# A pre-norm transformer layer on one core: the feed-forward's start, buffers and last chunk are rearranged

## The chip, the core and the metric

The kernel runs on one core of one Trainium2 chip. The metric is the device time of one execution in microseconds (us); the median of three runs of the kernel before is 1177.69 us (1175.36 to 1178.67). Engines go by the profile's names: PE is TensorE's matmuls, PEld its weight loads, DVE VectorE, ACT ScalarE, POOL GpSimd, SP the engine that only issues DMAs here.

## The reference, cut to what matters

The input x is 32 sequences of 256 rows with 128 features, float32.

```python
x = x + attn(layernorm(x))
x = x + ffn(layernorm(x))

def attn(x):            # 16 heads of 64
    h = silu(x @ W1.T + b1) @ W2.T + b2
    q, k, v = split(h @ Wg.T + bg)            # by heads
    dots = (q @ k.T) * 64 ** -0.5             # -inf where j >= i + 64
    return (softmax(dots) @ v).merge_heads() @ Wo.T + bo

def ffn(x):
    return gelu(x @ w1 + b1) @ w2 + b2        # 128 -> 512 -> 128, exact gelu
```

## The kernel before

**Groups and pairs.** The rows are worked in 16 groups of two sequences (512 rows). All of x lives in SBUF (`x_all`). In a group there are 8 units, one for each pair of heads (`unit`, u from 0 to 7). A unit does the scores of its pair for both sequences, and, for pairs one, two and three before it, the transposes of the probabilities, the values (`values`, line 600) and the product with Wo (`out_projection`, line 550). So after unit 7 of the last group some work is left over: the values of pairs 6 and 7, the transposes of pair 7's probabilities (slots 14 and 15) and the output products of pairs 5, 6 and 7, then the bias, four transposes and the residual (the task "ty"). The side tasks of the next group stand in a table, `TASKS`.

**Products by parts.** A float32 product is made of three: each operand is split into a high part (rounded to the matmul's type) and a low part (the rest), and hi x hi, lo x hi and hi x lo are summed in PSUM (`split_product`, lines 194 to 196). So each activation costs a cast (the high part) and a subtraction (the low part, `low`, line 991) on other engines.

**Feed-forward.** It runs after attention over the same 16 groups, called chunks here, each of 512 rows. For a chunk: mean and variance (`moments`, DVE), the inverse deviation (`inverse_deviations`, POOL: an addition L343 and a root by power L346), the normalised input (`normal_x`, DVE L1009, four instructions into `xn`), four transposes into a PSUM bank, its high part on ACT (`f_xnt_out`) and low part on DVE. Then four hidden products of three matmuls (`f_hidden`, quarter k into bank k), GELU on ACT with its result in one of four tiles (the profile calls them z, e, v, v), its high part `o_hi` and low part `o_lo`, and four down products that sum in one bank (`f_down`). Last, the bias on ACT (`y`), four transposes (`f_transpose_y`), the residual on DVE (L1207) and a 256 KB store by SP.
The low parts of quarters 0 to 2 are subtracted on DVE after a cast on ACT; both parts of quarter 3 are made by POOL (`f_g_parts`, L486 and L489).

**Order.** Each engine has a queue in program order, written by hand. TensorE's `step(c)` interleaves the down products of chunk c with the hidden products of chunk c+1; ahead of quarter 2 it transposes y of chunk c-1, ahead of quarter 3 the input of chunk c+2. DVE's `step(c)` makes the moments of chunk c+3, low parts 0 and 1, the residual of c-1, the input's low part of c+2, low part 2, and normalises c+3. The steps 2 to 11 are a loop; the first ones and the last four are written out. Between the last unit and step 0 there is a passage (lines 762 to 783 on TensorE, 970 to 982 on ACT, 1225 to 1235 on DVE), in which the leftovers of attention alternate with the hidden products of chunks 0 and 1. Chunk 0's high and low parts are written to `o_hi` and `o_lo`, whose first two quarters the last output products read.

Of the kernel before, what the change touches and what calls it, by code (L numbers as in the profile page):

```python
# [71 lines left out]
def preln_block(nc, x, w1t, w2t, wgt, wot, fw1, fw2, biases, out):  # L72
    ctx = ExitStack()
    with ctx:
# [56 lines left out]

        bank = [ctx.enter_context(nc.psum_tensor(f"bank{i}", [P, 512], F32)) for i in range(8)]
# [5 lines left out]
        f_hid_ps, f_down_ps, f_xt_ps, f_yt_ps = bank[0:4], bank[4:6], bank[6], bank[7]  # L138

# [45 lines left out]
        f_g_pool_hi, f_g_pool = sem("f_g_pool_hi"), sem("f_g_pool")  # L185
# [83 lines left out]
        F_MOMENTS_AT, F_NORMAL_AT = 3, 4  # L269
# [12 lines left out]

        def f_steps(eng, step):
            for c in range(2):
                step(c, c % 2)
            with eng.Fori(1, (GROUPS - 4) // 2) as m:
                for odd in range(2):
                    step(m * 2 + odd, odd)
            for c in range(GROUPS - 4, GROUPS):
                step(c, c % 2, left=min(3, GROUPS - 1 - c))  # L290
# [3 lines left out]
        def _(sp):  # L294
# [32 lines left out]
            with sp.Fori(0, GROUPS) as c:  # L327
                store(c)
            sp.wait_ge(stored, 16 * GROUPS)
# [3 lines left out]
        def _(pool):  # L333
# [51 lines left out]
            def unit(it, u, first, last):  # L385
# [13 lines left out]
                if u == F_MOMENTS_AT and last:  # L399
                    inverse_deviations(0, f_mv, f_rstd_step, f_rstd)  # L400
# [76 lines left out]
            for k in (2, 1):  # L477
                values_parts(GROUPS * PAIRS - k, PAIRS - k)


            def f_g_parts(c):

                k = HCHUNKS - 1
                pool.wait_ge(f_gelu_done, (c + 1) * HCHUNKS)
                pool.sem_inc(pool_passed, 1)
                pool.tensor_scalar(o_hi[:, k, :], g_f32[k], 1.0, 1.0, ALU.mult,  # L486
                                   ALU.mult).then_inc(f_g_pool_hi, 1)
                pool.wait_ge(f_g_pool_hi, c + 1)
                pool.tensor_tensor(o_lo[:, k, :], g_f32[k], o_hi[:, k, :].bitcast(F32),  # L489
                                   ALU.subtract).then_inc(f_g_pool, 1)  # L490
# [7 lines left out]
            inverse_deviations(1, f_mv, f_rstd_step, f_rstd)  # L498
            f_g_parts(0)
# [4 lines left out]
        def _(pe):  # L504
# [112 lines left out]

            def unit(it, u, first, last, held):
# [99 lines left out]
            def f_transpose_x(c):  # L718

                pe.wait_ge(f_xn, c)  # L720
                for b in range(BLOCKS):
                    last = pe.transpose(f_xt_ps[:, b * P:(b + 1) * P], xn[:, b, :], ident[:, :])
                last.then_inc(f_tx, 1)

            def f_hidden(c, odd, k):

                if k == 0:
                    pe.wait_ge(f_xnt, c)
                split_product(pe, f_hid_ps[k][:, :], w_parts(W_F1 + k * P), f_xnt_parts[odd]).then_inc(f_m1, 1)

            def f_down(c, odd, k):
                if k == HCHUNKS - 1:
                    pe.wait_ge(f_g_pool, c + 1)
                else:
                    pe.wait_ge(f_g, c * 3 + k + 1)
                last = split_product(pe, f_down_ps[odd][:, :], w_parts(W_F2 + k * P),
# [51 lines left out]
        def _(act):  # L788
# [191 lines left out]
            for k in range(HCHUNKS - 1):  # L980
                f_g_high(0, k)
# [290 lines left out]
```

## Time and profile before

| | us |
|---|---|
| median of 3 runs | 1177.69 |
| the profiled execution's own time | 1176.08 |
| its span, first to last instruction | 1174.3 |
| TensorE busy in the span | 1155.2 |
| VectorE busy | 911.2 |
| ScalarE busy | 1008.5 |
| GpSimd busy | 839.0 |

Busy time counts an instruction from start to end, and matmuls overlap: the next begins before the one ahead has ended. So for TensorE the distance from start to start tells more than the duration. Attention ends near 1045 us of the span, the feed-forward fills the rest.

### The profile page before, as it was taken

What the parts mean: (1) busy time and instruction counts of PE and PEld (TensorE: products, weight loads), DVE (VectorE), ACT (ScalarE), POOL (GpSimd) and SP (SyncE); (2) the same over time, 40 slices, a digit from 0 to 9 for tenths busy, and PEclk for the clock granted to TensorE, in tenths of its full rate; (3) what the DMA queues carried; (4) which work ended last, traced back from release to release, by engine and by line L of the source; (5) the groups of instructions that cost most, each with busy time, mean ns of one, the idle gap of its engine ahead of it and who ended that gap; (6) DMA issues with size and microseconds to landing.
All of it is one profiled execution on the core that took longest, in us unless ns stands there. A gap on an engine that the chain in (4) does not pass through costs nothing.

```text
span 1174.3 us, 32940 instructions
## 1 busy us (share of the span) xinstructions
PE 1155.2 (98%) x9624; PEld 946.5 (81%) x9624; DVE 911.2 (78%) x3638; ACT 1008.5 (86%) x3045; POOL 839.0 (71%) x1468
## 2 busy tenths in 40 slices
PE   8999999999999999999999999999999999998998
PEld 7778888888888888888888888888888888876776
DVE  6777777777777777777777777777778777857996
ACT  6888888888988888988889888889888888876886
POOL 6787867777777768677777777686777777765653
PEclk9999999999999999999999999999999999999999
DMA  6100000000000000000000000000000000000111
GB/s 185 55 1 3 2 0 0 0 0 0 0 0 0 0 0 0 0 0 0 0 0 0 0 0 0 0 0 0 0 0 0 0 0 1 2 1 16 39 36 54
DMA packets 13107, 11.58 MB, mean 10 GB/s; under 512 B 657, under 2 KB 10385, under 8 KB 13073
## 3 DMA queue, kind: packets, MB, share of 16 engines
q1 hardware_dynamic: 13072, 11.16, 3.2%
q8 instruction: 17, 0.28, 0.1%
q14 instruction: 18, 0.14, 0.0%
HBM read 6.96 MB, written 4.19 MB: 10 GB/s over the span
## 4 chain that ended last, share of the span: by engine, by line
PE 89%; DVE 7%; ACT 2%; issue 1%; POOL 1%; DVEq 0%; POOLq 0%; ACTq 0%
PE bank L614 18%; PE bank L582 17%; PE bank L596 14%; PE bank L194 13%; PE bank L195 11%; PE bank L196 11%; DVE xn L1009 3%; PE bank L593 2%; DVE o_lo L991 1%; ACT work L799 1%; DVE stats L997 1%; DVE x_all L1207 1%; PE bank L521 1%; PE bank L547 1%; PE bank L661 0%
## 5 line engine op out<-in xcount | busy, mean ns | idle before, releaser
L354 POOL TENSOR_SCALAR work<-work,inv_sum 128x192 f32<-128x192 f32 (+1 forms) x1024 | 451.6, 461 | 233.0 <-DVE inv_sum L1030 230.4
L799 ACT ACTIVATE work<-work,row_min 128x192 f32<-128x192 f32 (+1 forms) x1024 | 482.1, 473 | 119.7 <-DVE row_min L1021 119.7
L1021 DVE CUSTOM_DVE_ANT_0 work<-bank,mask 128x192 f32<-128x192 f32 (+1 forms) x1024 | 333.4, 387 | 140.2 <-PE bank L582 138.4
L614 PE MATMUL bank<-work,v 128*64 128x256 f32 (+1 forms) x2048 | 222.9, 360 | 1.0 <-ACT work L829 1.0
L596 PE MATMUL bank<-ident,work 128*128 128x128 f32 x1536 | 216.5, 272 | 0.0
L596 PEld LDWEIGHTS bank<-ident,work 128*128 128x128 f32 x1536 | 183.5, 140 | 17.3 <-issue 0.3
L799 ACT ACTIVATION_READ_ACCUMULATOR work<-work,row_min 128x1 f32 x1024 | 194.2, 190 | 0.0
L614 PEld LDWEIGHTS bank<-work,v 128*64 128x64 f32 x2048 | 136.3, 137 | 61.2 <-issue 2.4
L365 POOL TENSOR_TENSOR o_lo<-o_f,o_hi 128x512 fp32r<-128x512 f32 x128 | 165.5, 1293 | 10.7
L582 PE MATMUL bank<-k_hi,q_hi 64*128 64x192 f32 (+1 forms) x1024 | 158.3, 304 | 2.1 <-DVE q_lo L992 0.7
L582 PE MATMUL bank<-k_lo,q_hi 64*128 64x192 f32 (+1 forms) x1024 | 144.3, 276 | 0.0
L992 DVE SCALAR_TENSOR_TENSOR k_lo<-bank,bias,k_hi 128x512 fp32r<-128x512 f32 (+1 forms) x129 | 95.6, 741 | 62.7 <-ACT k_hi L790 62.7
L582 PE MATMUL bank<-k_hi,q_lo 64*128 64x192 f32 (+1 forms) x1024 | 144.1, 276 | 0.0
L1067 DVE COPY work<-bank 128x384 f32<-128x384 f32 x256 | 140.3, 548 | 1.4 <-PE bank L596 1.4
L582 PEld LDWEIGHTS bank<-k_hi,q_hi 64*128 64x128 f32 x1024 | 98.7, 187 | 28.7 <-issue 14.3
L829 ACT COPY work<-bank 128x384 f32<-128x384 f32 x256 | 119.1, 465 | 0.0
L194 PE MATMUL bank<-h_hi,w_hi 128*128 128x512 f32 x254 | 113.3, 446 | 0.0
L195 PE MATMUL bank<-h_lo,w_hi 128*128 128x512 f32 x254 | 100.4, 395 | 0.0
L196 PE MATMUL bank<-h_hi,w_lo 128*128 128x512 f32 x254 | 100.1, 394 | 0.0
L582 PEld LDWEIGHTS bank<-k_lo,q_hi 64*128 64x128 f32 x1024 | 99.2, 188 | 0.0
L582 PEld LDWEIGHTS bank<-k_hi,q_lo 64*128 64x128 f32 x1024 | 98.9, 188 | 0.0
L992 DVE SCALAR_TENSOR_TENSOR q_lo<-bank,bias_q,q_hi 128x512 fp32r<-128x512 f32 (+1 forms) x129 | 95.3, 739 | 0.0
(147 smaller groups left out, 2348.7 us busy)
## 6 DMA issues: line engine op xcount, KB each, us to landing
out<-x_all SPq DMA_DIRECT2D x16, 256.0 KB, 2.3
x_all<-in_wgt SPq DMA_DIRECT2D x2, 448.0 KB, 4.7
x_all<-in_wgt SPq DMA_DIRECT2D x2, 256.0 KB, 4.5
late_raw<-in_wot SPq DMA_DIRECT2D x1, 512.0 KB, 6.2
late_raw<-in_fw SPq DMA_DIRECT2D x2, 256.0 KB, 6.7
x_all<-in_x SPq DMA_DIRECT2D x2, 128.0 KB, 2.3
x_all<-in_x SPq DMA_DIRECT2D x1, 256.0 KB, 6.4
x_all<-in_wgt SPq DMA_DIRECT2D x2, 64.0 KB, 2.0
```

What stands on the lines that cost most here:

```text
L194: eng.matmul(out_ap, w[0], a[0], start=first, stop=False)
L195: eng.matmul(out_ap, w[0], a[1], start=False, stop=False)
L196: return eng.matmul(out_ap, w[1], a[0], start=False, stop=last)
L354: last = pool.tensor_scalar(a, a, inv_sum[:, s % 4, 2 * hd + i:2 * hd + i + 1], 1.0, ALU.mult, ALU.mult)
L365: pool.tensor_tensor(o_lo[:, p % 2, :], o_f32[:, :], o_hi[:, p % 2, :].bitcast(F32), ALU.subtract).then_inc(o_ready, 1)
L582: last = pe.matmul(dst, q[head, queries], own, start=n == 0, stop=n == 2)
L596: last = pe.transpose(s_ps[b][hd][:, SEQ * n + P * i:SEQ * n + P * (i + 1)], own[:, at:at + P], ident[:, :])
L614: last = pe.matmul(dst, v[:, 2 * b + j, head:head + HEAD_DIM], src, start=j == 0, stop=j == 1)
L799: last = act.activation(a, a, ACT.Exp, bias=row_min[:, s % 4, n:n + 1], scale=-1.0, accum_out=row_sum[:, s % 4, n:n + 1])
L992: return dve.scalar_tensor_tensor(out=dst, in0=src, scalar=bias[:, col:col + 1] if isinstance(col, int) else col, in1=hi.bitcast(F32), op0 ...
L1021: last = dve.tensor_tensor_reduce(out=probs[:, s % 4, PROBS_OFF[hd][i]:PROBS_OFF[hd][i] + KEYS[i]], in0=s_ps[s % 2][hd][:, M_OFF[i]:M_OFF[ ...
L1067: dve.tensor_copy(probs_t[:, b, 1, P:], s_ps[b][1][:, P:])
```

## The change

- Chunk 0's feed-forward begins directly behind the last unit: its hidden products go to banks 7, 6, 0 and 1 and its down products to bank 7, where before they used the banks of every chunk. The input of chunk 1 is transposed within the last unit, and its moments, as those of chunk 2, are taken in units 3 and 6.
- The first two quarters of chunk 0's activations get other tiles (`h_hi`, `h_lo`, `hs_hi`, `hs_lo`).
- POOL's part in quarter 3 goes: ACT casts all four quarters and DVE subtracts all four.
- Input c+3 is normalised in step c after the transposes of c+2, and the moments are taken one chunk further ahead (c+4).
- TensorE transposes the input of c+2 ahead of quarter 2 and y of c-1 ahead of quarter 3; y of chunk c is evacuated within step c.
- The last chunk's down products are made in two halves of 256 rows, each with its own evacuation, transposes, residual and store.

The diff, cut: functions that only moved to another place are left out.

```diff
+        f_parts = [(o_hi[:, k, :], o_lo[:, k, :]) for k in range(HCHUNKS)]
+        f_first_parts = [(h_hi[:, :], h_lo[:, :]), (hs_hi[:, :], hs_lo[:, :])] + f_parts[2:]
+        f_first_hid_ps, f_first_down_ps, last_ty_ps = (bank[7], bank[6], bank[0], bank[1]), bank[7], o_ps
+        f_last_down_ps, f_last_yt_ps = (bank[5], bank[0]), (bank[7], bank[6])
...
-        F_MOMENTS_AT, F_NORMAL_AT = 3, 4
+        F_MOMENTS_AT, F_NORMAL_AT = (3, 6), 4
...
         def f_steps(eng, step):
-            for c in range(2):
-                step(c, c % 2)
+            step(1, 1)
...
@@ sync: the last chunk's store
+            for b in range(2):
+                c, blocks = GROUPS - 1, slice((GROUPS - 1) * BLOCKS + 2 * b, (GROUPS - 1) * BLOCKS + 2 * b + 2)
+                sp.wait_ge(f_out, c + 1 + b)
...
@@ gpsimd
-            for k in (2, 1):
-                values_parts(GROUPS * PAIRS - k, PAIRS - k)
-            def step(c, odd, left=3):
-                if left >= 3:
-                    inverse_deviations(c + 2, f_mv, f_rstd_step, f_rstd)
-                if left:
-                    f_g_parts(c + 1)
+            values_parts(GROUPS * PAIRS - 2, PAIRS - 2)
+            inverse_deviations(2, f_mv, f_rstd_step, f_rstd)
+            values_parts(GROUPS * PAIRS - 1, PAIRS - 1)
+            def step(c, odd, left=GROUPS):
+                if left >= 4:
+                    inverse_deviations(c + 3, f_mv, f_rstd_step, f_rstd)
...
@@ tensor
+            def step(c, odd, left=GROUPS):
+                for k in range(HCHUNKS):
+                    if k == 2 and left >= 2:
+                        f_transpose_x(c + 2)
+                    if k == 3:
+                        f_transpose_y(c - 1)
+                    if left:
+                        f_down(c, odd, k)
+                        f_hidden(c + 1, 1 - odd, k)
+                    else:
+                        f_last_down(c, k)
+            def f_last_down(c, k):
+                pe.wait_ge(f_g, c * HCHUNKS + k + 1)
+                w, (hi, lo) = w_parts(W_F2 + k * P), parts(c, k)
+                for b in range(2):
+                    last = split_product(pe, f_last_down_ps[b][:, 0:SEQ], w, (hi[:, seq(b)], lo[:, seq(b)]),
+                                         first=k == 0, last=k == HCHUNKS - 1)
...
@@ tensor, unit: behind the values
+                if last and u == PAIRS - 1:
+                    f_transpose_x(1)
...
@@ tensor, the passage (the old one is printed above)
+            pe.wait_ge(wf_ready, 2)
+            f_hidden(0, 0, 0)
+            pe.wait_ge(f_xnt, 1)
+            f_hidden(0, 0, 1)
             values(end, PAIRS - 2, False)
             out_projection(end, PAIRS - 3, False)
+            for b in range(2):
+                transposes(end, SLOTS - 2 + b, False)
             for hd in range(2):
                 pe.wait_ge(pt_ready[hd], (end + 1) * SLOTS - 1)
+                f_hidden(0, 0, 2 + hd)
+            values(end, PAIRS - 1, False)
             out_projection(end, PAIRS - 2, False)
             for k in range(2):
+                f_down(0, 0, k)
+                pe.wait_ge(f_gelu_done, 3 + k)
                 f_hidden(1, 1, k)
             out_projection(end, PAIRS - 1, False)
+            f_down(0, 0, 2)
+            f_transpose_x(2)
+            f_hidden(1, 1, 2)
+            do(("ty", end, 0), last_ty_ps)
+            f_down(0, 0, 3)
+            f_hidden(1, 1, 3)
+            pe.wait_ge(x1_ready, GROUPS)
             f_steps(pe, step)
+            for b in range(2):
+                f_last_transpose_y(GROUPS - 1, b)
...
@@ scalar
+            def step(c, odd, left=GROUPS):
+                for k in range(HCHUNKS):
+                    if k == 3 and left:
+                        f_y_out(c, odd)
+                    if left:
+                        f_gelu(c + 1, k)
+                    if k == 1 and left >= 2:
+                        f_xnt_out(c + 2, odd)
+                    if left:
+                        f_g_high(c + 1, k)
...
+            f_gelu(0, 0)
+            f_gelu(0, 1)
             values_out(pairs - 2, PAIRS - 2, False)
+            for b in range(2):
+                probs_t_out(n - 2 + b, b)
+            f_g_high(0, 0)
+            f_g_high(0, 1)
             f_gelu(0, 2)
+            f_gelu(0, 3)
             values_out(pairs - 1, PAIRS - 1, False)
+            f_g_high(0, 2)
+            f_gelu(1, 0)
+            f_g_high(0, 3)
+            f_gelu(1, 1)
             projection_out(GROUPS - 1)
+            f_g_high(1, 0)
+            f_g_high(1, 1)
+            f_xnt_out(2, 0)
+            f_gelu(1, 2)
+            f_g_high(1, 2)
+            f_y_out(0, 0)
+            f_gelu(1, 3)
+            f_g_high(1, 3)
             f_steps(act, step)
...
@@ scalar and vector, unit 7 of the last group: f_xnt_out(1, 1) ahead of the second slot's
@@ exponentials (scalar) and between the two probs_t_out (vector); vector, unit 6:
+                if u == F_MOMENTS_AT[1] and last:
+                    dve.wait_ge(f_xn, 1)
+                    moments(2, 1, f_stats, f_mv)
...
@@ vector
+            def step(c, odd, left=GROUPS):
+                if left:
+                    f_g_out(c + 1, 0)
+                if left >= 2:
+                    f_xnt_out(c + 2, odd)
+                if left:
+                    f_g_out(c + 1, 1)
+                if left >= 3:
+                    normal_x(c + 3, c + 2, f_rstd, f_xn)
+                if left:
+                    f_g_out(c + 1, 2)
+                if left >= 4:
+                    dve.wait_ge(f_xn, c + 3)
+                    moments(c + 4, c + 3, f_stats, f_mv)
+                if left:
+                    f_g_out(c + 1, 3)
+                f_residual(c - 1)
...
             normal_x(2, 1, f_rstd, f_xn)
+            dve.wait_ge(f_xn, 2)
+            moments(3, 2, f_stats, f_mv)
+            for b in range(2):
+                probs_t_out(n - 2 + b, b)
+            for k in range(HCHUNKS):
+                f_g_out(0, k)
+            f_g_out(1, 0)
+            evacuate(("ty", GROUPS - 1, 0), last_ty_ps)
+            f_xnt_out(2, 0)
+            f_g_out(1, 1)
+            normal_x(3, 2, f_rstd, f_xn)
+            f_g_out(1, 2)
+            dve.wait_ge(f_xn, 3)
+            moments(4, 3, f_stats, f_mv)
+            f_g_out(1, 3)
...
+            for b in range(2):
+                f_last_residual(GROUPS - 1, b)
```

## Rows read from the trace of the kernel before

**Rows 1.** The page's chain that ended last, by engine.
```profile
PE 89%; DVE 7%; ACT 2%; issue 1%; POOL 1%; DVEq 0%; POOLq 0%; ACTq 0%
```
**Rows 2.** Busy by stretches: PE, PEld, DVE, ACT, POOL, clock, DMA share, GB/s.
```profile
1060.00:1077.00 17.00, 13.65 (x58) 10.38 (x59) 13.48 (x35) 11.51 (x20) 6.44 (x9) 0.90 0.00 0
...
1100.00:1160.00 60.00, 59.29 (x285) 46.21 (x284) 56.96 (x144) 49.29 (x81) 33.68 (x33) 1.00 0.13 38
```
**Rows 3.** Timeline of PE in the passage: start, duration, line, [idle before <- releaser].
```profile
1044.68 0.40 PE L196 MATMUL bank<-o_hi,w_lo 128*128 128x512 f32 x1
1046.12 1.73 PE L614 MATMUL bank<-work,v 128*64 128x256 f32 x16 [1.04 <-ACT work L829]
...
1058.95 0.50 PE L194 MATMUL bank<-o_hi,w_hi 128*128 128x512 f32 x1 [1.36 <-POOL o_lo L365]
...
1063.53 0.77 PE L194 MATMUL bank<-o_hi,w_hi 128*128 128x512 f32 x1 [2.18 <-DVE o_lo L991]
...
1070.12 0.50 PE L194 MATMUL bank<-o_hi,w_hi 128*128 128x512 f32 x1 [0.24 <-DVE o_lo L991]
```
**Rows 4.** Timeline of PE in a regular step.
```profile
1100.91 0.60 PE L746 MATMUL bank<-ident,y 128*128 128x128 f32 x4
1101.26 0.48 PE L194 MATMUL bank<-o_hi,w_hi 128*128 128x512 f32 x1
1101.58 0.39 PE L195 MATMUL bank<-o_lo,w_hi 128*128 128x512 f32 x1
...
1105.04 0.40 PE L196 MATMUL bank<-o_hi,w_lo 128*128 128x512 f32 x1
1105.54 0.50 PE L194 MATMUL bank<-s_hi,w_hi 128*128 128x512 f32 x1
```
**Rows 5.** Timeline of DVE in that step, and POOL's subtraction of o_lo beside it.
```profile
1106.00 2.38 DVE L1009 TENSOR_SCALAR xn<-x_all,mean_var,rstd 128x128 f32 x4
1108.55 0.87 DVE L997 BATCH_NORM_STATS2 stats<-x_all 128x6 f32 x4 [0.16 <-DVE xn L1009]
1109.86 0.66 DVE L991 TENSOR_TENSOR o_lo<-z,o_hi 128x512 fp32r<-128x512 f32 x1
...
1106.65 1.40 POOL L489 TENSOR_TENSOR o_lo<-v,o_hi 128x512 fp32r<-128x512 f32 x1
```
**Rows 6.** Timeline of PE and ACT at steps 13 to 15, and the page's row on stores.
```profile
1152.41 0.40 PE L194 MATMUL bank<-o_hi,w_hi 128*128 128x512 f32 x1
...
1165.14 0.40 PE L194 MATMUL bank<-o_hi,w_hi 128*128 128x512 f32 x1
...
1169.27 0.69 ACT L790 ACTIVATE y<-bank,bias 128x512 f32<-128x512 f32 x1 [2.66 <-PE bank L196]
...
out<-x_all SPq DMA_DIRECT2D x16, 256.0 KB, 2.3
```
**Rows 7.** xn in the attention part, and all of line 1009: ns min/median/max, first, last.
```profile
1019.88 1.32 DVE L1009 TENSOR_SCALAR xn<-x_all,mean_var,rstd 128x128 f32<-128x128 f32 x4
...
L1009 DVE TENSOR_SCALAR xn<-x_all,mean_var,rstd x124: 317/359/1469, 28.4 to 1154.8; 128x128 f32 x96, 128x128 f32<-128x128 f32 x28
```
**Rows 8.** Timeline of ACT: a GELU and the cast of its result.
```profile
1099.71 0.69 ACT L931 ACTIVATE z<-bank,bias 128x512 f32<-128x512 f32 x1 [0.50 <-PE bank L196]
1100.43 0.62 ACT L937 CAST o_hi<-z 128x512 fp32r<-128x512 f32 x1
```
**Rows 9.** Timeline of DVE in unit 6 of the last group.
```profile
1036.47 0.75 DVE L992 SCALAR_TENSOR_TENSOR k_lo<-bank,bias,k_hi 128x512 fp32r<-128x512 f32 x1 [0.84 <-ACT k_hi L790]
```
**Rows 10.** Timelines of POOL and DVE at the start, and line 346 over the span.
```profile
5.40 0.71 POOL L424 TENSOR_TENSOR rstd<-var_eps,minus_half 128x2 f32<-128x2 f32 x1 [0.38 <-DVE var_eps L1132]
...
5.64 0.42 DVE L991 TENSOR_TENSOR w_lo<-work,w_hi 128x256 fp32r<-128x256 f32 x1
6.72 0.42 DVE L991 TENSOR_TENSOR xnt_lo<-bank,xnt_hi 128x256 fp32r<-128x256 f32 x1
...
L346 POOL TENSOR_TENSOR rstd<-var_eps,minus_half x31: 1018/1019/1344, 23.2 to 1151.5; 128x4 f32<-128x4 f32 x31
```

More of the change, by code:

```diff
@@ L289, in f_steps @@
             for c in range(GROUPS - 4, GROUPS):
-                step(c, c % 2, left=min(3, GROUPS - 1 - c))
+                step(c, c % 2, left=GROUPS - 1 - c)
         @block.sync
@@ L398, in unit @@
                     inverse_deviations(it + 1, mv_ready, rstd_step, rstd_ready)
[L399 to L400 removed]
+                if u in F_MOMENTS_AT and last:
+                    inverse_deviations(F_MOMENTS_AT.index(u), f_mv, f_rstd_step, f_rstd)
                 if not (first and u < 2):
@@ new lines, in f_down, with f_transpose_y @@
+            def f_down(c, odd, k):
+                pe.wait_ge(f_g, c * HCHUNKS + k + 1)
+                last = split_product(pe, down_ps(c, odd)[:, :], w_parts(W_F2 + k * P), parts(c, k), first=k == 0,
+                                     last=k == HCHUNKS - 1)
+                if k == HCHUNKS - 1:
+                    last.then_inc(f_m2, 1)
+            def f_transpose_y(c):
+                pe.wait_ge(f_y, c + 1)
+                if not first_chunk(c):
+                    pe.wait_ge(f_out, c)
+                for b in range(BLOCKS):
+                    last = pe.transpose(f_yt_ps[:, b * P:(b + 1) * P], y[:, b * P:(b + 1) * P], ident[:, :])
+                last.then_inc(f_ty, 1)
@@ L618, in unit, with f_last_transpose_y @@
+            def f_last_transpose_y(c, b):
+                pe.wait_ge(f_y, c + 1 + b)
+                if b == 0:
+                    pe.wait_ge(f_out, c)
+                for n in range(2):
+                    at = b * SEQ + n * P
+                    last = pe.transpose(f_last_yt_ps[b][:, n * P:(n + 1) * P], y[:, at:at + P], ident[:, :])
+                last.then_inc(f_ty, 1)
             def unit(it, u, first, last, held):
@@ L715, in _ @@
             group(end, last=True)
[L718 to L736, printed above, removed]
-                                     (o_hi[:, k, :], o_lo[:, k, :]), first=k == 0, last=k == HCHUNKS - 1)
-                if k == HCHUNKS - 1:
-                    last.then_inc(f_m2, 1)
-            def f_transpose_y(c):
-                pe.wait_ge(f_y, c + 1)
-                if not (isinstance(c, int) and c < 1):
-                    pe.wait_ge(f_out, c)
-                for b in range(BLOCKS):
-                    last = pe.transpose(f_yt_ps[:, b * P:(b + 1) * P], y[:, b * P:(b + 1) * P], ident[:, :])
-                last.then_inc(f_ty, 1)
@@ L749, in step @@
-            def step(c, odd, left=3):
-                for k in range(HCHUNKS):
-                    if k == 2 and not (isinstance(c, int) and c < 1):
-                        f_transpose_y(c - 1)
-                    if k == 3 and left >= 2:
-                        f_transpose_x(c + 2)
-                    f_down(c, odd, k)
-                    if left and not (isinstance(c, int) and c < 1 and k < 2):
-                        f_hidden(c + 1, 1 - odd, k)
-            def first_hidden(k):
-                split_product(pe, f_hid_ps[k][:, :], w_parts(W_F1 + k * P), f_xnt_parts[0]).then_inc(f_m1, 1)
@@ L853, in unit @@
                     evacuate(("q", *pair_after(it, u)))
+                if last and u == PAIRS - 1:
+                    f_xnt_out(1, 1)
                 exponentials(n * 2 + 1, 2 * u + 1, (0,))
@@ L1104, in unit @@
                         probs_t_out(n * 2 - 2 + b, b)
+                        if last and u == PAIRS - 1 and b == 0:
+                            f_xnt_out(1, 1)
                 reciprocals(n * 2 + 1, 2 * u + 1)
```

168 lines of the change are left out of this document (62 added, 106 removed).

## The prediction

> **What bounds the kernel now.** I read the chain of waits first. It is TensorE for 89% of the span and VectorE for 7% [rows 1]; all of the attention part is TensorE's, and the change leaves the loop over groups alone. So only the stretch behind it, from about 1045 us on, has to be worked out. A table by stretches then shows three stages [rows 2]: the passage from attention to the feed-forward (TensorE busy 13.65 of 17.00 us from 1060 to 1077, granted clock 0.90 of full: with the two levels of 1.2 and 2.4 GHz that is 3.4 of the 17 us at the lower), the regular steps (1100 to 1160: TensorE 59.29, VectorE 56.96 of 60.00), and the end.
>
> Passage [rows 3]. TensorE starts the last product of output pair 4 at 1044.68, could go on at 1044.91, and starts the first product of step 1 at 1070.12: 25.2 us. The work in it: 45 products of 512 columns at 0.2325 us from start to start, 10.46 (0.23 in [rows 4]); two values of 1.67 each, 3.34; two blocks of seven head transposes with the slower product behind them, 1.54; three blocks of four transposes at 0.44, 1.32; two slower products behind the values, 0.22. That is 16.9. The other 8.3 are gaps and the slow clock: to 1046.12 (1.2), to 1058.95 for GpSimd's o_lo (1.5), ahead of the last transposes (0.9), to 1063.53 for VectorE's o_lo (2.5), some 1.5 for nine products at the low clock, to 1070.12 (0.4).
>
> Steps [rows 4, 5]. From 1070.12 (step 1) to 1152.41 (step 13) are 12 steps of 6.86 us [rows 3, 6]. TensorE's own work in one is 24 x 0.2325 + 2 x 0.44 = 6.46 (a block of four transposes takes 0.35, and the product behind it 0.32 in place of 0.23). The rest is the gap ahead of each step's first hidden product: it starts at 1105.54, though the product before it started at 1105.04, so 0.27 late and 0.1 slower. VectorE is the bound: xn from 1106.00, stats 1108.55, first o_lo 1109.86, with no idle but 0.16. Its round is 2.38 + 0.16 (xn) + 1.31 (moments) + 5 x 0.60 (three o_lo, one x low part, one residual) = 6.84. Inside, xn is dear: four instructions take 2.38, while in the attention part the same four took 1.32 [rows 7]. The excess lies where GpSimd subtracts o_lo (1106.65 to 1108.05) [rows 5], and the longest single one took 1469 ns against 317 for the shortest [rows 7].
>
> **The change part by part.** *Quarter 3 of each chunk's activations goes from GpSimd to ScalarE and VectorE* (every step). VectorE gains one subtraction, +0.60, and xn loses its obstacle: between 1.32 (as in [rows 7], there beside GpSimd tensor_scalars) and 2.38 (unchanged); I take 1.32, since the conflict seen in [rows 5] is removed. The 0.16 wait goes as well, as a subtraction now stands between xn and the next moments. New round: 1.32 + 1.31 + 6 x 0.60 = 6.23. Bounds 6.2 and 7.3. ScalarE: a GELU with the cast that waits for it costs 0.72 (1099.71 to 1100.43) [rows 8], a cast after it 0.52, four times; the input's high part 0.48 and y 0.58 with one GELU at 0.58 ahead of the former: 5.9. Both are under TensorE's 6.46. The order fits too. Counting from the step's start, hidden product 0 ends at 1.56, 1 at 2.95, 2 at 4.8, 3 at 6.63; ScalarE's high parts end at 2.9, 4.7, 6.2, 8.0; VectorE, in its new order, finds the low parts done at about 4.0, 5.9, 7.8 and 9.7, and TensorE asks for them at 6.5, 7.9, 9.6 and 11.4. The smallest slack is about 1.7. The x low part is wanted at 7.2 and ready near 5.2. The residual is done 0.4 or more ahead of the next transposes. So the step becomes 6.46. Thirteen of 6.46 and one of 6.02 without input transposes (6.46 - 0.44) are 90.0, where before it was 1165.14 - 1070.12 = 95.0 [rows 3, 6]: **-5.0**.
>
> *The passage.* Transposing chunk 1's input in the last unit adds 0.44 there, and moves the earliest start of what follows to 1045.35. Unit 6 gets chunk 2's moments on VectorE (1.31) and the root on GpSimd (1.3). VectorE had 0.84 idle there [rows 9], so the mask pass of the next unit comes 0.46 later; the root of unit 6 delays what GpSimd delivers to unit 7 by 1.0 to 1.3, and none of it is wanted within 0.7 after that. TensorE pays nothing but the second probabilities: with the input's high and low part beside them, these are ready at 1046.85 rather than 1046.1. Two hidden products (1.4) now stand ahead of the values that need them, to 1046.74: wait 0.15. After it I followed each wait: probabilities of the last pair 1050.4 and 1051.65, wanted 1050.75 and 1052.2; o_lo of pair 6 1052.0, wanted 1053.9; first activation 1052.3, wanted 1054.7; o_lo of pair 7 1056.8, wanted 1057.5; y 1059.1 (the last output product ends at 1058.4, and y takes 0.69 [rows 6]), wanted 1060.0; the last residual 1061.4, wanted 1061.9. Slack is 0.35 at least. Chunk 0's activations now lie in h and hs and not in o, so they no longer wait for the last output pairs. Chunk 2 is normalised in the wait for exponentials, beside GpSimd's work (2.0 allowed). So step 1 begins at 1045.35 + 16.44 + 0.15 = 1061.9, not 1070.12: **-8.2**. The clock dip goes with the gap ahead of it: before it TensorE had nothing but four transposes to do from 1060.1 to 1063.53, now it has no gap over 0.2. Bounds of this term: 0 (all gaps come back) and -8.3.
>
> *The end.* Before, from the first product of step 15 to the last landing: 1174.3 - 1165.14 = 9.16 [rows 6]. Now: three down products 2.1, transposes 0.44, then six products of 256 columns whose first half ends at +0.35 + 0.25; y, transposes, addition of that half beside the second half's product. The last half: product ends at 3.45, y 0.45 (0.69 for the whole [rows 6]), two transposes 0.45 and the addition 0.4 (both by the same proportion), queued behind the first half by some 0.15, issue 0.2 and landing 2.3 to 2.7 (the 256 KB stores took 2.3 from issue [rows 6]): 7.7. **-1.4**; bounds -0.6 (latencies do not shrink with width) and -1.8. GpSimd's o_lo, for which TensorE waited 0.25, is out of it.
>
> Sum: -5.0 - 8.2 - 1.4 = -14.6. The profiled execution took 1176.08 (span 1174.3), 1.6 under the median of the runs shown; set against that median the forecast is 1177.7 - 14.6 = **1163.1 us**.
>
> *A rule against it.* VectorE now subtracts the fourth quarter right behind the moments, when GpSimd begins the root. The row: at 5.64 a VectorE subtraction with both inputs in SBUF began while such a root (5.40 to 6.11) ran, and took 0.42 us, what the same width took at 6.72 from PSUM [rows 10]. The Trainium skill, "SBUF — State Buffer", section "Who interferes with whom", says that a VectorE instruction with two SBUF inputs shuts out, or is shut out by, a GpSimd instruction that reads SBUF, for the whole instruction. The same section puts a tensor_scalar like xn under that lock, and there the trace agrees (1.06 us of excess); for the root it does not in that row. By the row the sum stands; by the rule the steps gain nothing, which is rival (a) below.
>
> **The rivals.** (a) The root holds VectorE up. In the new order the root would start at about 9.4 of the step and last 1.02, and the next step's first subtraction falls at 9.8: 0.6 lost in every step. Round 6.23 + 0.62 = 6.85, the steps gain nothing, and the time is 1163.1 + 12 x 0.39 = 1167.8. For it: the root takes up to 1.34 instead of 1.02 in the steps [rows 10], so the two do meet; against it the row at 5.64. (By the rule of the Trainium skill page this is the outcome.) Chance 0.14. (b) xn stays at 2.38 although GpSimd is quiet: round 7.29, 12 x 0.83 = +10.0, 1173.1. Against it the 1.32 in [rows 7]. 0.04. (c) The passage keeps half its gaps, as each wait there has slack of under 1 us and in-order queues pass a delay on: +4.1, 1167.2. 0.10. (d) Slower: VectorE's queue has both (b) and the waits of its new order. The x low part stands second and would be waited for by 0.63, the others by 0.2 in all, if it never runs behind: 8.1 a step, 12 x 1.65 = +19.8, 1182.9. It decides from 7.9 a step (7.68 is no change). For it: VectorE has 96% of a step to do even in my forecast. Against it: a queue that is behind finds its waits over. 0.03.
>
> **How the numbers follow.** Forecast 0.69, its own range 1160.5 to 1166. With (a) and (c) inside the range is 1160.0 to 1169.5; left out are (b), (d) and a little of the others. A measurement of this kernel can tell about 0.3%, 3.5 us, from no change. Faster: forecast, (a), (b) and (c) less a little of (b), 0.95. Within: 0.02. Slower: 0.03.
>
> **What would show it.** Steps of 6.46 with no gap ahead of the first hidden product, VectorE's four xn at about 1.3, a chain of TensorE there; 6.85 would be (a), with a subtraction of 1.2 us. TensorE without gaps over 0.3 us from 1045 on, its clock at 1.00, and the first product of step 1 about 16.5 us after the last unit's output product. The end: two stores, the last landing 7.7 us after the last chunk's first product. I am wrong if the root and a subtraction meet, or if a wait in the passage is long enough for the clock to fall again.

## The result and the profile after

The changed kernel takes **1161.16 us** (median of 4 executions, 1160.66 to 1163.03), the kernel before beside it 1177.57 (1175.36 to 1178.67): a ratio of 0.9873, 95% interval 0.986 to 0.9886. A second set gave 1161.12 against 1176.12, 0.9875 (0.9859 to 0.9892). The forecast was 1163.1, with a range of 1160.0 to 1169.5 and 0.95 for faster.

The profiled execution took 1160.66. The page of the kernel after, its first lines and the chain by engine:

```profile
span 1158.5 us, 32973 instructions
...
PE 1146.7 (99%) x9636; PEld 945.8 (82%) x9636; DVE 903.7 (78%) x3655; ACT 1016.4 (88%) x3062; POOL 800.4 (69%) x1436
...
PE 96%; DVE 2%; ACT 1%; POOL 0%; issue 0%; DMA 0%; DVEq 0%
```

The chain is TensorE's for 96% instead of 89%, and VectorE's part of it fell from 7% to 2% [rows 1]. What [rows 2] showed as a stage with gaps is full. The kernel after, busy time by stretches (columns as there):

```profile
1044.00:1062.00 18.00, 18.00 (x107) 13.82 (x106) 11.77 (x32) 15.44 (x30) 9.06 (x12) 1.00 0.00 1
...
1060.00:1077.00 17.00, 17.00 (x85) 13.89 (x85) 16.52 (x53) 16.22 (x28) 4.66 (x6) 1.00 0.06 16
```

TensorE is busy for 18.00 of 18.00 us in the passage and its granted clock is 1.00, where [rows 2] had 13.65 of 17.00 and 0.90.

Three stretches add up to the gain. Both traces have one block of four y transposes in unit 5 of the last group. It stands ahead of nearly all that changed, and from the group before to it both kernels take 63.9 us. The kernel before, then the one after:

```profile
1030.70 0.60 PE L547 MATMUL bank<-ident,y 128*128 128x128 f32 x4
```

```profile
1029.15 0.60 PE L561 MATMUL bank<-ident,y 128*128 128x128 f32 x4
```

From there:

| stretch (us) | before | after | gain | forecast |
|---|---|---|---|---|
| unit 5 to step 1's first product | 39.42 | 31.14 | 8.28 | 8.2 |
| step 1 to the last chunk's first product | 95.02 | 89.95 | 5.07 | 5.0 |
| from there to the end | 9.16 | 8.26 | 0.90 | 1.4 |
| the span up to unit 5 | 1030.70 | 1029.15 | 1.55 | none |

The three gains sum to 14.25 us. The fourth line is not the change's work. Both kernels run the same loop over groups at 64.43 us a group, and the 1.5 us are there in the second group already (129.17 against 127.66). The last experiments find where it comes from.

**The passage.** Timeline of TensorE in the kernel after, first products and blocks only:

```profile
1042.92 0.48 PE L201 MATMUL bank<-o_hi,w_hi 128*128 128x512 f32 x1
...
1045.19 1.73 PE L628 MATMUL bank<-work,v 128*64 128x256 f32 x16
...
1053.14 0.39 PE L201 MATMUL bank<-h_hi,w_hi 128*128 128x512 f32 x1
...
1058.46 0.60 PE L561 MATMUL bank<-ident,y 128*128 128x128 f32 x4
...
1060.29 0.40 PE L201 MATMUL bank<-o_hi,w_hi 128*128 128x512 f32 x1
```

None of these rows has a bracket: every wait of [rows 3] is gone. The row at 1053.14 is chunk 0's first down product, which reads its first quarter from h. The attention's last output product (1055.93, from the same view) comes after it.

**The step.** Timelines of TensorE, VectorE and GpSimd in the kernel after, from one block of input transposes to the next:

```profile
1101.84 0.60 PE L636 MATMUL bank<-ident,xn 128*128 128x128 f32 x4
...
1108.29 0.60 PE L636 MATMUL bank<-ident,xn 128*128 128x128 f32 x4
...
1102.10 0.68 DVE L1035 TENSOR_TENSOR o_lo<-z,o_hi 128x512 fp32r<-128x512 f32 x1
1103.23 0.69 DVE L1035 TENSOR_TENSOR s_lo<-bank,s_hi 128x512 fp32r<-128x512 f32 x1 [0.45 <-ACT s_hi L883]
...
1104.44 1.11 DVE L1053 TENSOR_SCALAR xn<-x_all,mean_var,rstd 128x128 f32 x4
...
1106.07 0.86 DVE L1041 BATCH_NORM_STATS2 stats<-x_all 128x6 f32 x4
...
1101.73 1.01 POOL L373 TENSOR_TENSOR rstd<-var_eps,minus_half 128x4 f32<-128x4 f32 x1
```

The step is 6.45 us (1101.84 to 1108.29). The four xn took 2.38 in [rows 5] and take 1.11, and VectorE idles 0.45 in a step: it is no longer the bound.

### The profile page after: what moved, and what is told of

The parts are those of the page before. It is cut to its first block, busy times and chain, and to the rows that moved or that the text cites. A ratio compares the mean times of both kernels' runs of the same rounds, so it can differ in the third digit from the quotient of the medians.

```text
span 1158.5 us, 32973 instructions
## 1 busy us (share of the span) xinstructions
PE 1146.7 (99%) x9636; PEld 945.8 (82%) x9636; DVE 903.7 (78%) x3655; ACT 1016.4 (88%) x3062; POOL 800.4 (69%) x1436
## 4 chain that ended last, share of the span: by engine, by line
PE 96%; DVE 2%; ACT 1%; POOL 0%; issue 0%; DMA 0%; DVEq 0%
PE bank L628 18%; PE bank L596 17%; PE bank L201 15%; PE bank L610 14%; PE bank L202 13%; PE bank L203 13%; PE bank L607 2%; ACT work L839 1%; PE bank L535 1%; PE bank L561 1%; PE bank L636 1%; PE bank L660 1%; DVE work L1065 0%; DMA x_all<-in_x 0%; POOL w_lo L469 0%
```

## The experiments

**1. Was it GpSimd's work, or its place?** The changed kernel, with the fourth quarter's parts back on GpSimd, ahead of the root:

```diff
             def step(c, odd, left=GROUPS):
+                if left:
+                    f_g_parts(c + 1)   # gpsimd: tensor_scalar o_hi, tensor_tensor o_lo
                 if left >= 4:
                     inverse_deviations(c + 3, f_mv, f_rstd_step, f_rstd)
```

> The changed kernel with quarter 3's parts given back to GpSimd, which now makes them ahead of the root, 0.9 to 3.0 us into the step, while xn stands at 5.4 to 6.4 of it. Theory A (GpSimd's work costs only where it lies beside xn): xn x4 stays at 1.1 us, the step at 6.45, the span within 1 us of the changed kernel's 1158.5. Theory B (this much GpSimd work in a step slows VectorE wherever it lies, and taking it away was the gain): steps near 6.85, span 1163.

Measured: 1161.9 us, steps of 6.45. The span is 1160.1, 1.6 over the changed kernel's, but 1.85 of difference is there at unit 5 already (1031.00 against 1029.15). VectorE and GpSimd in one step of this kernel:

```profile
1099.87 1.11 DVE L1072 TENSOR_SCALAR xn<-x_all,mean_var,rstd 128x128 f32 x4
...
1101.50 0.87 DVE L1060 BATCH_NORM_STATS2 stats<-x_all 128x6 f32 x4
...
1102.70 1.29 POOL L518 TENSOR_TENSOR o_lo<-v,o_hi 128x512 fp32r<-128x512 f32 x1
```

GpSimd's subtraction now falls behind xn, and xn still takes 1.11. So the steps gained because nothing large of GpSimd's stands beside xn; that the work left GpSimd is not needed for it.

**2 and 3. The same GpSimd instruction at two places.** One subtraction of 128x512 whose result nobody reads, released by the low part ahead of xn (first kernel) or by the one ahead of the moments (second):

```diff
+                if left >= 3:
+                    pool.wait_ge(f_g, (c + 1) * HCHUNKS + 2)     # second kernel: + 3
+                    pool.tensor_tensor(late_raw[:, 0:512], late_raw[:, 512:1024], late_raw[:, 1024:1536],
+                                       ALU.subtract)
```

> The changed kernel with one more GpSimd subtraction of 128x512 on a spare tile in each of steps 0 to 12, begun when low part 1 is done, that is together with xn. Theory A (lock between xn and a GpSimd instruction): xn x4 grows from 1.1 to about 2.35, VectorE's round from 5.95 to 7.2, the step to 7.2, 12 x 0.75 = 9 more: span 1167.5. Theory B (xn was slow for its place in the queue or its addresses): xn 1.1, step 6.45, span 1158.5.

> The same extra GpSimd subtraction, begun when low part 2 is done, that is together with the moments. Theory A: the moments stay at 0.87 + 0.38 us, the subtraction behind them is held by 0.2 at most, which the idle 0.45 of VectorE's round covers: step 6.45, span 1158.5 to 1159.5. Theory B (any GpSimd load slows VectorE): VectorE's round over 6.45, step 6.9 or more, span 1164.

Measured, at xn: 1169.48 us, and two steps in a row of 6.98 and 6.81 (mean 6.9). At the moments: 1161.42 us and 6.45. The kernel with it at xn, VectorE, GpSimd and the wait of TensorE that follows:

```profile
1104.54 2.09 DVE L1057 TENSOR_SCALAR xn<-x_all,mean_var,rstd 128x128 f32 x4
...
1104.70 1.33 POOL L512 TENSOR_TENSOR late_raw<-late_raw 128x512 f32<-128x512 f32 x1 [1.33 <-DVE o_lo L1039]
...
1109.86 0.63 PE L664 MATMUL bank<-ident,y 128*128 128x128 f32 x4 [0.31 <-DVE x_all L1131]
```

The kernel with it at the moments:

```profile
1099.97 0.87 DVE L1045 BATCH_NORM_STATS2 stats<-x_all 128x6 f32 x4
1100.14 1.30 POOL L512 TENSOR_TENSOR late_raw<-late_raw 128x512 f32<-128x512 f32 x1 [3.46 <-DVE o_lo L1039]
...
1104.80 1.11 DVE L1057 TENSOR_SCALAR xn<-x_all,mean_var,rstd 128x128 f32 x4
```

xn beside it takes 2.09 instead of 1.11, the moments keep 0.87. The instruction costs 0.98 on VectorE at one place and nothing at the other; I had put 1.25, so the steps came out shorter than expected. Of the 8.8 us over the changed kernel's profiled 1160.66, the steps explain 12 x 0.44 = 5.3 and an early stretch 2.7 (experiments 11 and 12).

**4. What taking moments and xn further ahead is worth.** Moments first and xn last in the step, for the same chunk, with TensorE's new order kept:

```diff
             def step(c, odd, left=GROUPS):
+                if left >= 3:
+                    moments(c + 3, c + 2, f_stats, f_mv)
...
-                if left >= 3:
-                    normal_x(c + 3, c + 2, f_rstd, f_xn)
...
-                    moments(c + 4, c + 3, f_stats, f_mv)
...
                 f_residual(c - 1)
+                if left >= 3:
+                    normal_x(c + 3, c + 2, f_rstd, f_xn)
```

> The changed kernel with the inputs taken no step sooner: the moments of chunk c+3 stand first in VectorE's step c and its xn last. Theory A (the order decides when xn is ready): low part 3 ends at 8.65 of the step, the residual at 9.3, xn at 10.35, which is 3.9 of the next step, where TensorE wants to transpose at 2.8. The loop from the transposes over hidden product 3, GELU, cast, low part 3, residual and xn takes 7.5, so steps of 7.5 with TensorE waiting for xn, span 1158.5 + 12 x 1.05 = 1171. Theory B (VectorE's work is the same and under TensorE's, so the order costs nothing): step 6.45, span 1158.5.

Measured: 1175.91 us and steps of 7.67. TensorE and VectorE of this kernel:

```profile
1102.05 0.66 PE L635 MATMUL bank<-ident,xn 128*128 128x128 f32 x4 [0.98 <-DVE xn L1052]
...
1105.51 0.69 DVE L1034 TENSOR_TENSOR o_lo<-v,o_hi 128x512 fp32r<-128x512 f32 x1 [0.18 <-ACT o_hi L893]
1107.34 0.69 DVE L1034 TENSOR_TENSOR o_lo<-v,o_hi 128x512 fp32r<-128x512 f32 x1 [1.14 <-ACT o_hi L893]
...
1108.55 1.11 DVE L1052 TENSOR_SCALAR xn<-x_all,mean_var,rstd 128x128 f32 x4
```

xn is cheap here too (1.11), yet the step is 1.22 longer, 14.6 over twelve. VectorE idles 1.14 for the last cast and only then comes to xn, and TensorE idles 0.98 for xn. In the changed kernel xn and the moments stand where that idle time was. The order is thus worth as much as the whole change gained. TensorE's wait names xn; the moments were moved together with it, and a kernel with only one of the two moved was not run.

**5. The quarter alone.** The kernel before, with only the fourth quarter taken from GpSimd:

```diff
-                if left:
-                    f_g_parts(c + 1)          # gpsimd
...
+                    f_g_high(c + 1, 3)        # scalar
...
                     normal_x(c + 3, c + 2, f_rstd, f_xn)
+                if left:
+                    f_g_out(c + 1, 3)         # vector
```

> The kernel before with one part of the change alone: quarter 3's parts on ScalarE and VectorE. Theory A: in the steps xn x4 falls from 2.4 to about 1.1 and the step from 6.86 to 6.45 to 6.5, 5 us less over steps 1 to 12; in the passage chunk 1's successor is normalised without GpSimd beside it, about 1 us less; the gaps of the passage stay. Time 6 us under the kernel before, ratio 0.995. Theory B (the fourth subtraction, 0.60, eats what xn gives back): steps 6.8, ratio 0.999.

Measured: 1170.09 us against 1175.77, ratio 0.995 (0.9934 to 0.9967), with steps of 6.45 (12 x 0.41 = 4.9 us) and xn at 1.12. TensorE in the passage of this kernel:

```profile
1045.17 1.73 PE L611 MATMUL bank<-work,v 128*64 128x256 f32 x16 [1.04 <-ACT work L823]
...
1058.02 0.49 PE L194 MATMUL bank<-o_hi,w_hi 128*128 128x512 f32 x1 [1.36 <-POOL o_lo L365]
...
1068.66 0.50 PE L194 MATMUL bank<-o_hi,w_hi 128*128 128x512 f32 x1 [0.24 <-DVE o_lo L986]
```

The waits of 1.04, 1.36 and 0.24 are those of [rows 3], to the hundredth; the one of 2.18 is 0.37 here, and the stretch from unit 5 to step 1 takes 38.84 us against 39.42. The clock is why the shorter wait gives so little: it is 0.50 from 1060 to 1066 in this kernel, and the products from 1061.80 to 1065.64 take 0.63 each. Steps and passage are separate gains: the quarter alone brings the first and 0.6 of the 8.3 of the second.

**6. The homes of chunk 0's activations.** All four quarters back in the o tiles, which forces the last output product ahead of the first down product:

```diff
-        f_first_parts = [(h_hi[:, :], h_lo[:, :]), (hs_hi[:, :], hs_lo[:, :])] + f_parts[2:]
+        f_first_parts = f_parts
...
             out_projection(end, PAIRS - 2, False)
+            out_projection(end, PAIRS - 1, False)
...
-            out_projection(end, PAIRS - 1, False)
             f_down(0, 0, 2)
```

ScalarE's casts of quarters 0 and 1 move behind the last evacuation of the projection, for the same reason.

> The changed kernel with chunk 0's quarters 0 and 1 in the common tiles o again. They can then be written only when the last output product has read them, so both sides' last output product goes ahead of the first down product. Theory A (the homes are what lets the passage close): TensorE waits about 2.5 us for GpSimd's low part of pair 7 and about 2 us for cast and subtraction of quarter 0: 4.5 us more, with the slower clock behind the gap up to 6, span 1163 to 1164.5. Theory B (the order of the passage alone made the gain, the homes give little): under 1 us more.

Measured: 1169.62 us (1168.18 to 1170.38), ratio 0.9944 (0.9927 to 0.996). TensorE in the passage:

```profile
1058.52 0.50 PE L201 MATMUL bank<-o_hi,w_hi 128*128 128x512 f32 x1 [2.07 <-POOL o_lo L392]
...
1061.49 0.80 PE L201 MATMUL bank<-o_hi,w_hi 128*128 128x512 f32 x1 [2.01 <-DVE o_lo L1035]
```

The same kernel, busy time in the stretch behind the first wait:

```profile
1060.00:1064.00 4.00, 2.51 (x6) 2.05 (x7) 1.90 (x3) 1.75 (x4) 0.00 (x0) 0.67 0.00 0
```

Two waits of 2.0 us are back, and behind them the granted clock is 0.67: the product at 1061.49 takes 0.80 instead of 0.40 to 0.50. From unit 5's transposes to step 1 it is 37.24 us against 31.14: the homes, with the order that they allow, carry 6.1 of the 8.3. The median lies 8.5 above the changed kernel's; the rest is not of the passage, as the profiled execution is 2.8 late in the second group already (130.43 against 127.66).

**7 and 8. The end.** First the last chunk's down product, y, residual and store as one piece again (`f_last_down` becomes `f_down`, one store instead of two):

> The changed kernel with the last chunk whole (one evacuation, four transposes, one residual, one store). From its first product to the end of the span: 8.26 us in the changed kernel. Theory A (narrower instructions shorten the tail): 0.24 (y) + 0.2 (transposes) + 0.3 (residual) more, 9.0. Theory B (the two halves queue behind each other and the store's landing hides the rest): 8.3.

Measured: 9.39 us from the last chunk's first product to the end, against 8.26: the halves are worth 1.13, half as much again as expected. (The total, 1164.83, holds some 2.7 of early clock.) Then, in the changed kernel, the wait at the end of it. Kernel after, TensorE and VectorE:

```profile
1150.24 0.28 PE L201 MATMUL bank<-o_hi,w_hi 128*128 128x256 f32 x1
...
1152.26 0.28 PE L203 MATMUL bank<-o_hi,w_lo 128*128 128x256 f32 x1
...
1151.82 0.69 DVE L1035 TENSOR_TENSOR o_lo<-v,o_hi 128x512 fp32r<-128x512 f32 x1 [1.14 <-ACT o_hi L894]
...
1152.43 0.68 DVE L1127 TENSOR_TENSOR x_all<-bank,x_all 128x512 f32<-128x512 f32 x1
...
1153.26 0.63 PE L660 MATMUL bank<-ident,y 128*128 128x128 f32 x4 [0.72 <-DVE x_all L1127]
```

The transposes of y of chunk 14 write the bank that the residual of chunk 13 reads. That residual stands in VectorE's queue behind the last low part, for which VectorE waits 1.14. A regular step of the same kernel, for comparison:

```profile
1099.04 0.40 PE L201 MATMUL bank<-o_hi,w_hi 128*128 128x512 f32 x1
...
1103.67 0.60 PE L660 MATMUL bank<-ident,y 128*128 128x128 f32 x4
...
1101.50 0.69 DVE L1127 TENSOR_TENSOR x_all<-bank,x_all 128x512 f32 x1
```

Counted from TensorE's first product of the step, the residual is done at 3.15 in the regular step and at 2.87 in the last one, so it is not late. TensorE is early: it comes to the transposes at 4.63 in the regular step and is free for them at about 2.1 in the last, where no hidden products and no input transposes stand between the down products. The edit puts the residual ahead, into VectorE's wait:

```diff
                     f_g_out(c + 1, 1)
+                if left == 1:
+                    f_residual(c - 1)
...
-                f_residual(c - 1)
+                if left != 1:
+                    f_residual(c - 1)
```

> The changed kernel, where in step 14 VectorE adds the residual of chunk 13 behind low part 1 and not behind low part 3. Theory A (the transposes of y of chunk 14 wait for it: 0.72 idle in the changed kernel): they follow the third down product at once, the last down products start 0.8 sooner, from the last chunk's first product to the end of the span 7.45 instead of 8.26. Theory B (low part 3 of the last chunk is what they would wait for next): 0.1 to 0.3 less only.

Measured: the wait is gone and the end is 7.42, as expected. Once more the total did not show it, 1161.62, as this execution was 1.7 late in the second group already (129.38 against 127.66). The next two runs therefore have four executions each.

**9 and 10. Is the shorter end to be seen in the median?**

> The changed kernel once more, as the yardstick for the two versions timed beside it. 1161.2 us, 0.986 to 0.988 of the kernel before.

> The changed kernel with the residual of chunk 13 put behind the first low part of step 14 instead of behind the fourth. One look at it showed the end 0.84 us shorter, but an early spell of slow TensorE clock in the same execution hid that in the total. Theory (the end was sized wrong by that one wait): over many executions the median is 0.8 us below the changed kernel, about 0.9865 of the kernel before, and the profile shows 7.4 us from the last chunk's first product to the end. Rival (the spread of the early spells, some 3 us, is larger than what the wait is worth): the two medians lie within 0.4 us in either order although the end in the profile is shorter.

Measured: 1161.12 (1160.86 to 1162.51) and 1162.69 (1159.91 to 1162.8), ratios 0.9875 and 0.9878 with intervals 0.0033 and 0.0036 wide. Theory and rival both missed the number: the median is 1.6 above the changed kernel's, neither 0.8 below it nor within 0.4. The rival's reason, a spread larger than what the wait is worth, fits better: the end in the profile is 7.3 us, as short as in the run before, and one execution (1159.91) is lower than any of the changed kernel. Something of up to 3 us varies that has nothing to do with the edit.

**11 and 12. The early spells.** From each profile were read the start of the v product of unit 1 in the first group, unit 5's transposes in the second group, the time between them, and the granted clock in one stretch of 4 us and three of 2 us.

| kernel | v product | transposes | between | clock 22:26 | clock 32:34, 34:36, 36:38 |
|---|---|---|---|---|---|
| after | 30.58 | 127.66 | 97.08 | 0.66 | 1.00, 1.00, 1.00 |
| after, again | 30.71 | 127.79 | 97.08 | 0.59 | 1.00, 1.00, 1.00 |
| before | 30.52 | 129.17 | 98.65 | 0.57 | 0.64, 0.51, 1.00 |
| residual sooner, first run | 30.70 | 129.38 | 98.68 | 0.57 | 0.68, 0.50, 0.97 |
| residual sooner, second run | 30.99 | 130.55 | 99.56 | 1.00 | 0.50, 0.50, 0.64 |
| shared homes | 31.00 | 130.43 | 99.43 | 1.00 | 0.50, 0.50, 0.66 |

The code up to there is the same in all, and the time between has three values: 97.1 without a spell at 1.2 GHz in 32 to 38 us, 98.7 with a short one, 99.4 to 99.6 with a longer one. This is the 1.55 us of the first table. In all of them TensorE had stood idle shortly before: 2.2 us up to 21.5, and 1.1 to 2.6 us up to the v product. This does not tell the cause, as it holds for the two without a spell behind 32 us as well. Two kernels fill these times with products whose results nobody reads; both also have the residual sooner:

```diff
                 if first and u == 0:
+                    keep_warm(10)
                     pe.wait_ge(wv_ready, 1)
...
                 if first and u == 1:                # second kernel only
+                    pe.wait_ge(v_ready, 2)
+                    keep_warm(10)
                     pe.wait_ge(wv_ready, 2)
```

> The version before it, and ten rounds of products whose results nobody reads ahead of the first unit's v products, where TensorE waits from 19 to 21.5 us for the low part of k. Theory (TensorE's clock falls to 1.2 GHz in spells of the first group because it stood idle shortly before, and the spells are what differs between executions): with the idle time covered the spells get shorter, the unit-5 landmark of the last group comes at 1029 us or earlier, and the median is 1 to 2 us below the version before it. Rival (the spells come from the idle time ahead of the first product at the start, or from something else, and the added products only delay the first unit): the median is the same or up to 1 us later.

> The version with ten added products ahead of the first v products, and ten more ahead of v product 4 of the first group, where TensorE stands idle from 28 to 30.5 us. With the first ten alone the slow spell at 22 to 26 us was gone (clock 1.00) and the one at 33 to 37 us was there. Theory (each spell follows an idle time of some 2 us): both spells are gone, the clock is 1.00 from 19 us on, the unit-5 landmark of the last group comes 1 to 2 us sooner, and the median is 1160 us or below, 0.985 or 0.986 of the kernel before. Rival (a spell comes in this stretch whatever stands ahead of it): a slow spell of 2 us or more is still there between 22 and 40 us, and the median is the same as without the additions, 1161 to 1163 us.

Measured: with the first ten 1162.35 (1161.2 to 1163.25), ratio 0.9885 (0.9868 to 0.9901). The clock is 1.00 from 22 to 26, but so it is in two executions of the table that have no added products; the spell at 32 to 38 is there (98.67 between the two marks), and unit 5 of the last group came at 1030.82, not at 1029 as expected. With both **1160.36** (1160.16 to 1160.74, 4 executions), ratio 0.9865 (0.9848 to 0.9883). Busy time by stretches, the kernel after and then the one with both:

```profile
22.00:26.00 4.00, 4.00 (x36) 3.73 (x34) 0.62 (x5) 3.30 (x8) 3.73 (x8) 0.66 0.00 0
26.00:32.00 6.00, 4.33 (x32) 3.47 (x28) 5.83 (x26) 5.59 (x20) 5.33 (x7) 1.00 0.27 80
32.00:38.00 6.00, 6.00 (x58) 4.94 (x59) 4.32 (x22) 4.78 (x16) 5.26 (x8) 1.00 0.65 184
```

```profile
22.00:26.00 4.00, 4.00 (x41) 3.57 (x41) 2.01 (x9) 4.00 (x11) 3.73 (x7) 1.00 0.01 2
26.00:32.00 6.00, 5.61 (x44) 4.97 (x43) 5.66 (x19) 5.39 (x20) 5.67 (x8) 1.00 0.21 49
32.00:38.00 6.00, 5.60 (x54) 4.57 (x55) 4.33 (x23) 4.31 (x13) 4.80 (x7) 1.00 0.76 217
```

The clock is 1.00 throughout, and the time between the marks is 97.14. The mark in the last group came at 1029.79, 1.0 sooner than with the first ten alone. Against the changed kernel's 1029.15 it is late, since this execution was 0.5 late from the first scores on (15.16 against 14.66). The mean granted clock of the whole execution is 1.000 in all four, while the sixteen of the first set and of experiments 9 to 11, which lack the second ten, have 0.997 to 0.999. In each of the other thirteen profiles of this document the clock is below 1.00 from 22 to 26 or from 32 to 38, or in both; in this one in neither.

Why were the first ten worth nothing alone? The v product of unit 1 writes the bank that VectorE's low part of k reads, and in twelve of the fourteen profiles it starts 0.1 us after that low part ends (in the other two TensorE itself is busy until 0.2 to 0.3 after). The low part stands behind xn. The kernel after, then the second run with the sooner residual, which has no slow clock from 22 to 26:

```profile
28.51 1.32 DVE L1053 TENSOR_SCALAR xn<-x_all,mean_var,rstd 128x128 f32<-128x128 f32 x4
25.94 2.56 POOL L469 TENSOR_TENSOR w_lo<-x_all,w_hi 128x512 fp32r<-128x512 f32 x2
```

```profile
27.74 2.49 DVE L1053 TENSOR_SCALAR xn<-x_all,mean_var,rstd 128x128 f32<-128x128 f32 x4
26.36 2.53 POOL L469 TENSOR_TENSOR w_lo<-x_all,w_hi 128x512 fp32r<-128x512 f32 x2
```

In the four rows of the table where TensorE is slow at 22 to 26, xn comes after GpSimd's subtractions and takes 1.32; in the two where it is not, xn falls beside them and takes 2.5, as in the steps of the kernel before. The low part of k ends at about the same time in both, and what TensorE saved is lost. With the first ten xn took 2.49, with both 2.51.

What remained open is whether the second ten would do alone, and whether the spell would stay away in many more executions than four; neither was tried. In the medians the version with both additions and the sooner residual is the fastest: 0.8 us under the changed one, and its highest execution (1160.74) is below the lowest of the changed kernel's second set (1160.86), though not of its first (1160.66). The intervals of the two ratios overlap, so the claim rests on the spread and on the parts seen in the traces (0.84 at the end, 1.5 to 2.4 where a spell is avoided).

## Why the prediction was right, and where its steps missed

- **The steps, -5.0; measured -5.07.** 6.46 was forecast and 6.45 found. xn went lower than its assumed 1.32, to 1.11: the row that it was taken from [rows 7] still had GpSimd instructions beside it. VectorE's round is 6.00 busy and 0.45 idle, not 6.23; this changed nothing, as TensorE sets the step. The mechanism (GpSimd's subtraction beside xn) is shown by experiments 1 to 3 and 5. What the prediction did not see is that moving the subtraction away in time would have done as well.
- **The passage, -8.2; measured -8.28.** No gap, clock 1.00. Of this the homes and the order they allow are worth 6.1 (experiment 6). The 0.15 us wait that was put in for the second probabilities did not come, nor did half the gaps of rival (c).
- **The end, -1.4; measured -0.90.** This step failed. "The residual is done 0.4 or more ahead of the next transposes" was worked out for the regular step and holds there. The prediction put the last transposes of y behind "three down products 2.1" and still kept the slack of a step in which they stand at 4.6. The residual is done at 2.87 of the last step, so TensorE waits 0.72, and the end is 0.84 longer (experiment 8). The sign "no gap over 0.2" holds for the passage, of which it was said, and not for the end. Without that wait the end is 7.42, 0.3 shorter than the 7.7 that I had summed: the last addition ends at 4.9 of the step, as in the sum, and issue and landing of the last store take 2.5 where I had put 2.8.
- **Rival (a), the root against the subtraction.** It fell. The two met as the prediction feared (root 1101.73 to 1102.74, subtraction from 1102.10), and they took 1.01 and 0.68, as each does alone. The sign "I am wrong if the root and a subtraction meet" was thus drawn too wide. By the rule of the Trainium skill's "SBUF — State Buffer", section "Who interferes with whom", VectorE's subtraction with two SBUF inputs would have waited 0.6; the trace does not agree. In the other order it does. The kernel before had, in twelve of its steps, the root starting 0.22 behind such a subtraction:

```profile
1103.60 0.68 DVE L991 TENSOR_TENSOR o_lo<-e,o_hi 128x512 fp32r<-128x512 f32 x1
1103.82 1.34 POOL L346 TENSOR_TENSOR rstd<-var_eps,minus_half 128x4 f32<-128x4 f32 x1
```

  The root took 1.34 instead of 1.02 and the subtraction no more than alone. This is the 1.34 that the prediction counted for the rival: the two did meet, and GpSimd paid, off the path. For xn the same section's lock fits: 1.11 alone, 2.09 beside a GpSimd subtraction of 1.33 (experiment 2).
- **Rivals (b) and (d).** xn left 2.38 as soon as GpSimd was quiet, in the kernel after and in experiment 5; VectorE never became late.
- **The total.** 14.6 was subtracted from the median of the runs before (1177.7). The three stretches gave 14.25. Between the medians lie 16.4 in the first set and 15.0 in the second. In the profiled pair the spans differ by 15.8, and the 1.55 above 14.25 are the early spells. That they are the rest in the medians too is likely, as they differ between executions of either kernel, but the other executions have no trace.

## What to carry to other kernels

When an instruction of one engine is dear at one place and cheap at another, look at what another engine runs beside it, and try moving either one in time before moving work to a third engine. A slack worked out for the regular step must be worked out again for the last ones, where the engine that waits has less work ahead of what it waits for, and asks for it sooner. And before a difference below a few microseconds is put down to an edit, compare a landmark ahead of it in the two traces.

## What the runs showed of the hardware

- Four xn of 128x128 on VectorE take 1.11 us alone and 2.09 beside a GpSimd subtraction of 128x512 (1.33); beside the same instruction four BATCH_NORM_STATS2 keep 0.87.
- A GpSimd root of 128x4 (1.01) and a VectorE subtraction with both inputs in SBUF (0.68) ran together with no loss when the root began first. When the subtraction had begun 0.22 sooner, the root took 1.34 and the subtraction 0.68. With larger GpSimd work both can lose. In the kernel after, VectorE and GpSimd in the passage:

```profile
1053.69 0.81 DVE L1035 TENSOR_TENSOR o_lo<-v,o_hi 128x512 fp32r<-128x512 f32 x1 [2.23 <-ACT o_hi L894]
1054.05 1.60 POOL L392 TENSOR_TENSOR o_lo<-o_f,o_hi 128x512 fp32r<-128x512 f32 x1
```

  Both are longer than alone (0.68, and 1.30 at 1049.01 in the same view), by 0.13 and 0.30. The two overlap for 0.45. When GpSimd's began, VectorE's would have run for 0.32 more, and GpSimd's loss is about that much; what cost VectorE its 0.13 is not shown.
- One and the same code up to 38 us had, from execution to execution, no spell of TensorE at 1.2 GHz behind 30 us, a short one or a longer one, which shifted all that follows by 0, 1.6 or 2.4 us. With TensorE's idle time filled at both places the profiled execution had no spell and all four a mean clock of 1.000; that the filling is the cause is likely and, with four executions, not shown, as five other profiles have no spell behind 32 us without it.
